# Moving eight message splits, adding constant products in TensorE's waits, and halving the last output block in a graph layer with attention

## What was changed

The ScalarE and VectorE splits of tiles 67 to 74 move from block 79 to blocks 75 to 78, two at each (SPLIT_AT); their segments stay at block 79. TensorE makes products of constants ("unread"), which nothing reads, ahead of some of its waits. The fourth value product of a unit stands one half group of the hidden product earlier. The last output block is made, activated, added and stored in two halves of 256 columns.

```diff
+    SPLIT_AT = [LAST_AT - 4 + (t - PARKED) // 2 if PARKED <= t < MD - MR else TILES_AT[t] for t in range(MD)]
...
+    def out_columns(b):
+        return (slice(0, D),) if b < NB - 1 else (slice(0, D // 2), slice(D // 2, D))
...
         for b in range(NB):
-            sp.wait_ge(S["o_ready"], b + 1)
-            for lo, hi in CUTS:
-                sp.dma_start(out[b * RB + lo:b * RB + hi, :], o[lo:hi, b, :]).then_inc(S["out_done"], 16)
-        sp.wait_ge(S["out_done"], 32 * NB)
+            for n, part in enumerate(out_columns(b)):
+                sp.wait_ge(S["o_ready"], b + n + 1)
+                for lo, hi in CUTS:
+                    sp.dma_start(out[b * RB + lo:b * RB + hi, part], o[lo:hi, b, part]).then_inc(S["out_done"], 16)
+        sp.wait_ge(S["out_done"], 32 * (NB + 1))
...
-            for t in range(MD):
-                if TILES_AT[t] == n:
+            for t in range(MD - MR):
+                if SPLIT_AT[t] == n:
                     split_msg(t)
-        for t in range(MD, 2 * MD):
+        for t in range(MD - MR, 2 * MD):
...
                 for t in range(MD - MR):
-                    if TILES_AT[t] == n:
+                    if SPLIT_AT[t] == n:
                         split_msg(t)
                 drain(n)
...
+        out_sh(3)
+        out_add(3)
+        for n in range(2):
+            out_sh(4, n)
+            out_add(4, n)
...
+        def unread(count, bank):
+            for _ in range(count):
+                pe.matmul(ps[:, bank, 384:512], ident[:, :], ones[:, :], start=True, stop=True)
...
         pe.wait_ge(S["consts"], 13)
+        unread(20, 7)
         for b in range(3):
             transpose_block(b)
...
             pe.matmul(ps[0:RB, b, :], ones_r[:, :], bself_l[:, :], start=False, stop=True).then_inc(S["agg_mm"], 1)
+        unread(22, 5)
...
         mm.then_inc(S["hid_mm"], 1)
+        unread(4, 5)
         pe.wait_ge(S["hid_ready"], 1)
...
         mm.then_inc(S["wt_mm"], 1)
+        unread(5, 5)
         pe.wait_ge(S["wt_ready"], 1)
...
         mm.then_inc(S["wt_t"], 1)
+        unread(7, 5)
         pe.wait_ge(S["wt2_ready"], 1)
...
         mm.then_inc(S["wt_t"], 1)
+        unread(13, 6)
         pe.wait_ge(S["w_ready"], 1)
...
+        unread(7, 2)
         pe.wait_ge(S["kf_ready"], 1)
...
             def turn(j):
                 q = NB * v + j
+                if first(v):
+                    unread((0, 5, 9, 4, 11)[j], 7)
                 pe.wait_ge(S["prob_ready"], q + 1)
...
             def values(h):
                 if h == 0:
+                    if first(v):
+                        unread(6, 7)
                     pe.wait_ge(S["att_lo"], NB * (v + 1))
...
             h1(17)
+            values(3)
             h1(18)
-            values(3)
             h1(19)
...
-            for f in range(FB):
-                mm = three(ps[0:RB, OB[b], :], ht_h[:, f, cut], ht_l[:, f, cut], w2_h[:, f, :], w2_l[:, f, :],
-                           f == 0, f == FB - 1)
-            mm.then_inc(S["o_mm"], 1)
+            for n, cols in enumerate(out_columns(b)):
+                for f in range(FB):
+                    mm = three(ps[0:RB, OB[b] + n, cols], ht_h[:, f, cut], ht_l[:, f, cut],
+                               w2_h[:, f, cols], w2_l[:, f, cols], f == 0, f == FB - 1)
+                mm.then_inc(S["o_mm"], 1)
```

More of the change, by code:

```diff
@@ L842, in _ @@
         for b in range(NB):
-            act.wait_ge(S["o_sh"], b + 1)
-            nc.scalar.activation(o[:, b, :], o[:, b, :], ACT.Silu).then_inc(S["o_act"], 1)
+            for n, cols in enumerate(out_columns(b)):
+                act.wait_ge(S["o_sh"], b + n + 1)
+                nc.scalar.activation(o[:, b, cols], o[:, b, cols], ACT.Silu).then_inc(S["o_act"], 1)
     @block.vector
@@ L1286, in _, with out_sh, out_add @@
         lo_h(4)
[L1288 to L1295, removed]
+        def out_sh(b, n=0):
+            cols = out_columns(b)[n]
+            dve.wait_ge(S["o_mm"], b + n + 1)
+            dve.scalar_tensor_tensor(out=o[:, b, cols], in0=ps[0:RB, OB[b] + n, cols], scalar=hrn[:, b:b + 1],
+                                     in1=b2b[0:RB, cols], op0=ALU.mult, op1=ALU.add).then_inc(S["o_sh"], 1)
+        def out_add(b, n=0):
+            cols = out_columns(b)[n]
+            dve.wait_ge(S["o_act"], b + n + 1)
+            dve.tensor_tensor(o[:, b, cols], o[:, b, cols], x1r[:, b, cols], ALU.add).then_inc(S["o_ready"], 1)
         dve.wait_ge(S["fin_in"], 48)
@@ L1301, in _ @@
             out_add(b)
-        for b in range(3, NB):
-            out_sh(b)
-            out_add(b)
+        out_sh(3)
[3 more added lines that the diff above has]
+            out_add(4, n)
     @block.tensor
```

## The program it belongs to

```python
# x (625, 512); src, dst, type (10000)
h = layernorm(x)
agg = h @ W_self.T + b_self
agg += segment_sum((h @ W_rel[type].T + b_rel)[tails], heads)      # 5000 ids by relation, both directions:
agg += segment_sum((h @ W_rel[type + 8].T + b_rel)[heads], tails)  # 16 tables of 625 x 512
x = x + relu(agg)
xn = l2norm(layernorm(x)) * gamma
w = (softmax(wl, -1) / s + softmax(wl, -2) / L) / 2                # wl = silu(k @ aw1 + b) @ aw2 + b, L = 100
kc, vc = w.T @ k, w.T @ v                                          # 8 groups x 100 x 128
att = softmax(q @ kc.T / 128 ** 0.5)                               # 128 heads, 625 x 100
z = att @ vc                                                       # 625 x 16384
h1 = silu(l2norm(z) * g1 @ W1 + b1)                                # 625 x 1024
out = x + silu(l2norm(h1) * g2 @ W2 + b2)                          # 625 x 512
```

## Where the time went without the edit

| what | value |
|---|---|
| time, median of 3 runs | 2087.97 us (2084.46 to 2090.72) |
| the profiled execution's own time | 2087.22 us |
| its span | 2085.5 us |
| mean granted TensorE clock | 0.974 of full speed |
| PE busy | 2012.7 us (97%) |
| DVE busy | 1282.0 us (61%) |
| POOL busy | 956.9 us (46%) |
| ACT busy | 731.4 us (35%) |

### One profiled run, no edit

How to read it: one execution, slowest core, us unless ns; L and a number is a source line. 1 busy time by engine, 2 the same in 40 slices (tenths; PEclk the granted TensorE clock), 3 DMA queues, 4 the chain that set the end, 5 groups by cost and what they waited for, 6 DMA issues and landing times.

```text
span 2085.5 us, 29415 instructions
## 1 busy us (share of the span) xinstructions
PE 2012.7 (97%) x10258; PEld 1707.2 (82%) x10258; DVE 1282.0 (61%) x2243; ACT 731.4 (35%) x1075; POOL 956.9 (46%) x882
## 2 busy tenths in 40 slices
PE   7999998868999999999999999999999999999999
PEld 6877776346888888888888888888888888888887
DVE  6997765665555555655655555656565555555564
ACT  2113433432333333333333333333333333333344
POOL 3665657722444444444444444444444444444440
PEclk9999998569899999999999999999999999999999
DMA  5568966772121111221211221111212111211130
GB/s 168 156 199 284 286 206 173 202 213 70 45 85 65 64 64 64 83 86 65 68 64 64 67 82 64 64 64 66 95 72 68 64 64 64 79 70 64 45 121 25
DMA packets 62556, 209.42 MB, mean 100 GB/s; under 512 B 10863, under 2 KB 15087, under 8 KB 49448
## 3 DMA queue, kind: packets, MB, share of 16 engines
q1 hardware_dynamic: 48648, 164.17, 23.2%
q0 software_dynamic: 13280, 43.53, 7.3%
q10 hardware_dynamic: 576, 1.05, 0.2%
HBM read 185.62 MB, written 23.10 MB: 100 GB/s over the span
## 4 chain that ended last, share of the span: by engine, by line
PE 85%; DVE 3%; DMA 2%; POOL 1%; ACT 1%; issue 1%; ACTq 0%
PE ps L1311 24%; PE ps L1313 24%; PE ps L1312 24%; PE ps L1524 5%; PE ps L1575 3%; DMA msg<-h_table,row_i 2%; POOL msg L548 1%; PE ps L1388 1%; PE ps L1389 1%; DVE msg_l L858 1%; ACT msg_h L622 0%; PE ps L1482 0%; PE ps L1495 0%; PE ps L1502 0%; PE ps L1660 0%
## 5 line engine op out<-in xcount | busy, mean ns | idle before, releaser
L1311 PE MATMUL ps<-w_h,z_h 128*125 128x512 f32 x1280 | 514.7, 402 | 1.6 <-DVE acc L1143 1.6
L1313 PE MATMUL ps<-w_h,z_l 128*125 128x512 f32 x1280 | 504.4, 394 | 0.0
L1312 PE MATMUL ps<-w_l,z_h 128*125 128x512 f32 x1280 | 503.7, 394 | 0.0
L556 POOL TENSOR_TENSOR w_l<-w_raw,w_h 128x512 fp32r<-128x512 f32 x256 | 335.7, 1339 | 233.0 <-ACT w_h L622 229.0
L587 POOL TENSOR_TENSOR prob<-prob,srec 125x400 f32<-125x400 f32 x160 | 136.9, 856 | 510.7 <-DVE srec L1166 510.7
L1143 DVE TENSOR_TENSOR acc<-acc,ps 125x512 f32<-125x512 f32 x320 | 218.8, 684 | 131.7 <-PE ps L1313 131.7
L1313 PEld LDWEIGHTS ps<-w_h,z_l 128*125 128x125 f32 x1280 | 237.3, 185 | 59.6
L732 ACT ACTIVATE prob<-prob 125x400 f32<-125x400 f32 x160 | 86.1, 538 | 557.4 <-DVE prob L1162 557.4
L1311 PEld LDWEIGHTS ps<-w_h,z_h 128*125 128x125 f32 x1280 | 237.5, 186 | 43.7 <-DVE z_l L1177 2.1
L1312 PEld LDWEIGHTS ps<-w_l,z_h 128*125 128x125 f32 x1280 | 238.0, 186 | 42.5
L613 POOL TENSOR_TENSOR zacc<-zacc,zsq 128x628 f32<-128x628 f32 x128 | 198.7, 1553 | 117.7 <-ACT zsq L757 117.7
(11 more groups left out here) (224 smaller groups left out, 3431.4 us busy)
## 6 DMA issues: line engine op xcount, KB each, us to landing
w_raw<-in_wz_w SPq DMA_DIRECT2D x64, 1024.0 KB, 4.8
wq_raw<-in_wq_t SPq DMA_DIRECT2D x32, 1024.0 KB, 6.7
h_table<-hout SPq DMA_DIRECT2D x80, 224.0 KB
wr_raw<-in_w_rel_t SPq DMA_DIRECT2D x64, 256.0 KB, 4.1
brow<-bqk_rows SPq DMA_DIRECT2D x32, 200.0 KB, 3.3
brel<-in_b_rel SPq DMA_DIRECT2D x16, 256.0 KB, 4.9
wkv<-in_w_kv SPq DMA_DIRECT2D x4, 1024.0 KB, 8.5
msg<-h_table,row_i POOLq DMA_INDIRECT x166, 4.2
```

The costliest lines, as they stand in the source:

```text
L556: pool.tensor_tensor(w1_l[f][:, h, :], w1_raw[:, h, :], w1_h[f][:, h, :].bitcast(F32), ALU.subtract).then_inc(S["w1_lo"], 1)
L1311: pe.matmul(dst, lh, rh, start=start, stop=False)
L1312: pe.matmul(dst, lh, rl, start=False, stop=False)
L1313: return pe.matmul(dst, ll, rh, start=False, stop=stop)
```

## Measured

Run time went down by 0.85%.

The kernel after takes 2068.98 us (median of 4 runs, 2067.13 to 2073.02) against 2087.11 us before (four runs too): a ratio of 0.9915, with a 95% interval of 0.9893 to 0.9936. The profiled execution took 2067.13 us, the shortest of the four, with a span of 2065.4 us; its gap to the span before, 20.1 us, is therefore somewhat more than the 18.1 us between the medians.

What follows compares the result with a forecast made beforehand. TensorE was taken to bound most of the span, except at the seam after the last table block, where late splits held the gathers, which then set the pace; 11 + 6 + 1.4 + 0.5 = 19 us gave 2069 us, range 2062 to 2078.

Steps and rivals of the forecast that it cites:

- The moved splits: After the last table block: splitting eight tiles during blocks 75 to 78 moves the 340.28 gather to about 329, 11 us.
- The constant products: In TensorE's waits: products of constants hold the granted clock up, counted as 6 of 8 us.
- the four parts: Constant products: 2.9 us at the forty products, 3 in the first unit, about 1 at the transposes, 1 at the start.
- The moved value product: End of the last unit: more cover for its eviction saves about 1.4 of 1.64 us idle in 2000 to 2040.
- The halved last block: Last output block: halving it gives perhaps 0.5 us after paying for its shorter matmuls.
- the two large terms: The moved splits after the last table block, 11 us, and the constant products in TensorE's waits, 6 us.
- The other side: In 32 units: moved value product makes TensorE wait 1 us each for an eviction, ending at 2101 us; slower 0.03.

## Looking back

### Why the prediction held, and the step of it that did not

The main cause of the measured outcome is the eight message splits moved from the last table block to the four blocks before it. That move alone, in the kernel before, took 2076.24 us against 2087.44: 11.2 us, 0.9945 with an interval of 0.9923 to 0.9966, where the whole change gives 18.1 us between medians.

**The moved splits, 11 us forecast.** The forecast was that the next eight gathers would run beside the tables, the drain of the last table block come near 303 us, the self block start near 311, and the gather that stood at 340.28 leave near 329. The trace has 302.17, 310.42 and 329.13 us. The mechanism was right: with that drain as early but the splits back at the last block, the kernel took 2082.8 us and its second direction started at 315.83 us instead of 308.60. The 329.13 holds some luck: 1.0 of the 11.2 us gained by then came from the start of the kernel, which the forecast had counted with the constant products. From the last table block to the last gather the traces differ by 12.2 us. About 2 of them come behind 329.13, where the gathers were faster: fewer of the second direction's 83 took over 1.15 us (12 against 19). That number went from 12 to 33 between the traces of kernels with the moved splits, so this part is not shown to belong to the change. The forecast left two things out. What limits the start afterwards is the save of the last table: GpSimd idles 6.97 us for it. And the late splits, between whose segments TensorE waited, had also cost clock: the self block took 15.98 us before, at 0.50 for its first 4.24 us, and 13.93 with the splits moved alone.

**The constant products, 6 us forecast.** Without them the kernel took 2074.67 us against 2068.98: 5.7 us. The traces place it: 1.0 us at the start, 0.7 at the transposes, 2.8 at the 40 products with w (2.9 forecast), 1.6 in the first unit. The first unit was put too high, at 3 us, and the four parts were then cut from 8 us to 6 without a row for it: that the sum came right is luck. In that unit the second and the fourth value product wait 2.04 and 0.80 us for VectorE with no constant product ahead, and the granted clock from 505 to 516 us was 0.69, so both levels, 1.2 and 2.4 GHz, occurred there. The Trainium skill ("TensorE: Matmul & The Clock Gate", Part 1: The HAM clock gate) says that a monitor sets the clock by how busy the engine has been, and that it starts out throttled; the trace agrees: in both kernels the matmuls of 512 columns took 0.63 us or more each up to 16 us and 0.39 or 0.40 after 20.5, and the 40 products took 7.47 us behind a wait of 2.94, and 4.71 behind a filled one.

**The moved value product, 1.4 us forecast: this step failed.** It said that "the moved value product gives the last unit's eviction more cover". TensorE's idle time in the 40 us around the end of the last unit went from 1.64 to 1.46 us. The last eviction did wait for its value product before, but a second limit stood 0.15 us behind: ScalarE's square of each head waits for GpSimd's sum of the squares of the head before, 2.36 us from one head to the next, and with the product early that chain ends only 0.1 us sooner within the unit. With two buffers for the squares, which takes that wait away, the idle time was 0.87 us in the one run made. That is still above the forecast 0.2 us; what is left there is a wait for VectorE's last addition.

**The halved last block, 0.5 us forecast.** From its first product to the end of the span it took 10.64 us before and 9.66 after, 1.0 us less, twice the forecast. No run has the halves alone: with the splits and these two small steps, but no constant products, the kernel was 1.6 us faster than with the splits alone, which is within the spread of the runs. Its matmuls of 256 columns start 0.119 us apart, where those of 512 columns start 0.232 apart, so halving cost TensorE some 0.1 us in all; the chain behind it shrank: VectorE's scale, ScalarE's activation and VectorE's addition take 0.48, 0.42 and 0.43 us for half a block instead of 0.75, 0.63 and 0.69.

The sum of 19 us came out near the measured 18.1 because the wrong term was a small one: the value product gave 1.2 us less than forecast, the halves 0.5 more, and the two large terms held.

**The other side** was that the moved value product would make TensorE wait 1 us for an eviction in each of 32 units. It did not come: between the second unit's first score and the last output block the kernel after gains about half a microsecond more.

### What to carry to other kernels

Where a queue of gathers stands still, look for the work of another engine that must free its slots, and ask whether that engine has idle time earlier; moving that work forward paid 11.2 us here without any saving in the work itself. An early release is worth nothing while something else stands ahead of the released step in its queue. Before a product is moved to give an eviction more time, follow the eviction's own chain: if two engines hand it from one to the other, the product is only the first of the things that it waits for.

### What was not expected of the hardware

A gather on GpSimd takes 0.95 us, but up to 1.4 us when it is issued while VectorE is in the middle of a split. The timeline of the kernel after has both kinds; the first pair is a gather issued during a drain.

```profile
287.35 0.69 DVE L919 TENSOR_TENSOR hout<-ps,brel 125x512 f32<-125x512 f32 x1 [0.83 <-PE ps L1324]
287.65 0.94 POOL L554 DMA_INDIRECT msg<-h_table,row_i  x1 [0.31 <-issue]
...
313.70 0.95 POOL L554 DMA_INDIRECT msg<-h_table,row_i  x1 [0.30 <-DVE msg_l L865]
...
314.13 0.69 DVE L865 TENSOR_TENSOR msg_l<-msg,msg_h 128x512 fp32r<-128x512 f32 x1 [0.55 <-ACT msg_h L628]
...
327.32 0.69 DVE L865 TENSOR_TENSOR msg_l<-msg,msg_h 128x512 fp32r<-128x512 f32 x1
327.54 1.28 POOL L554 DMA_INDIRECT msg<-h_table,row_i  x1 [0.30 <-DVE msg_l L865]
```

A split that begins 0.43 us after the gather costs it nothing; one that began 0.22 us before it adds 0.33 us, 0.14 less than the 0.47 that were left of the split. This holds throughout that trace: of the 46 gathers issued with at least 0.33 us of a message split left, 45 took 1.14 to 1.41 us, each longer than 0.95 by 0.12 to 0.14 us less than its split still had to run (the other, at 0.94 us, was issued 0.04 us after its split had begun). A drain, which takes one of its two inputs from PSUM, costs nothing: the 28 gathers issued with at least 0.34 us of one left took 0.94 or 0.95 us. Gathers over 1.15 us numbered 12 in the profiled execution after, 13 with the splits alone, and 33 in the execution of 2083.04 us without constant products, whose 83 gathers took 92.2 us instead of 83.4. As the gathers follow one another with 0.30 us between them and no other wait, this goes straight into the time: the 8.8 us are nearly all of the 9 by which that execution's last gather came later. The Trainium skill ("GPSIMD Engine Reference", 1. Specifications) says that GpSimd shares its SBUF interfaces with VectorE and that they contend when a VectorE instruction has two SBUF inputs, as this split does; the trace agrees, by 0.33 us on that gather, and by the drains, which have one. What it costs a whole kernel was not tested by a run of its own, and why one execution has 12 slow gathers and another 33 stays open.
